# Decoder layer: scores and maxima ahead of the halves, turns and values' products in a run

## What was changed

TensorE now does all three score pieces before any turn: two pieces, six projection products, the third piece, three products. Then come the turns, and straight behind them the values' products; the other nine projection products follow. In heads 1 and 2 the third piece of turns joins the first two, in the bank that also holds v's turns (`misc`); in heads 0 and 3 it stays in the first piece's bank, behind three products. VectorE takes all maxima of a head before its halves of turned pieces. ScalarE does the exponentials ahead of the third piece's copy in heads 0 and 3, and behind the copies in heads 1 and 2. GpSimd makes the second head's bias ahead of its part of v. Three warming products at TensorE's start are left out.

```diff
--- before.py
+++ after.py
@@ -214,6 +214,12 @@
     score[2], flip[2] = score[0], flip[0]
     o_ps = banks[6]
     misc = banks[7]
+    AT_ONCE = (1, 2)
+
+    def flip_bank(j, k):
+
+        return misc if k == 2 and j in AT_ONCE else flip[k]
+
     o_parts = o_ps[:, 0:TB * VP * HD].rearrange("p (b x c) -> p b c x", b=TB, x=VP)
     misc_v = misc[:, :].rearrange("p (b h c) -> p b h c", b=TB, h=HG)
 
@@ -329,12 +335,14 @@
             if works(s, 0) and not (isinstance(s, int) and s == 0):
                 split_w(s, V)
             if has(s, -1):
+                make_bias((s - 1) * HG + 1, 1)
+            if has(s, -1):
 
                 pool.wait_ge(v_second_done, s)
                 nc.gpsimd.tensor_tensor(v[:, 1 - par, :, :, 2, :], v_rest[:, :, :, :],
                                         v[:, 1 - par, :, :, 1, :], ALU.subtract).then_inc(v_done, 1)
             if has(s, -1):
-                for j in range(1, HG):
+                for j in range(2, HG):
                     make_bias((s - 1) * HG + j, j % 2)
             split_late(s, 2)
             if works(s, 1):
@@ -407,24 +415,35 @@
                     act.wait_ge(att_flipped, s - 1)
                     wait(act, att_stored, (s - 2) * 16)
                     nc.scalar.activation(att_t[:, :], misc[:, :], ACT.Copy, scale=1.0 / PROB_UP).then_inc(att_t_done, 1)
+                def exponentials():
+                    top_of = (s - 1) * HG + j
+                    act.wait_ge(top_done, top_of + 1)
+                    if j == 0:
+                        wait(act, inv_done, (s - 2) * 2)
+                    for i in (3, 2, 0, 1):
+                        cols = probs[:, j % 2, BLOCK_AT[i]:BLOCK_AT[i] + P * (i + 1)]
+                        last = nc.scalar.activation(cols, cols, ACT.Exp, bias=neg_top[:, j % 2, i:i + 1],
+                                                    scale=scale, accum_out=sums[:, 1 - par, j, i:i + 1])
+                    last.then_inc(exp_done, 1)
+
+                if j == 1 and has(s, 0):
+                    qk_hi(s, Q)
                 if has(s, -1 if j else -2):
                     h = (s - 1) * HG + j - 1
                     for k, (lo, hi) in enumerate(PIECE_AT):
+                        if k == 2 and j not in AT_ONCE and has(s, -1):
+                            exponentials()
                         act.wait_ge(flipped, h * 3 + k + 1)
                         if k == 0:
 
                             wait(act, o_done, h - 1)
-                        nc.scalar.activation(pt_half[HI][:, (j - 1) % 2, lo:hi], flip[k][:, 0:hi - lo],
+                        nc.scalar.activation(pt_half[HI][:, (j - 1) % 2, lo:hi], flip_bank(j, k)[:, 0:hi - lo],
                                              ACT.Copy, scale=PROB_UP).then_inc(pt_hi_done, 1)
-                        if k == 0 and j == 1 and has(s, 0):
-                            qk_hi(s, Q)
                         if k == 1 and j == 0 and has(s, -1):
                             v_first(s, par)
                         if k == 2 and j == 0 and has(s, -1):
                             v_second(s, par)
                 else:
-                    if j == 1 and has(s, 0):
-                        qk_hi(s, Q)
                     if j == 0 and has(s, -1):
                         v_first(s, par)
                         v_second(s, par)
@@ -432,22 +451,12 @@
                     qk_hi(s, K)
                 if j == 2 and isinstance(s, int) and s >= UNITS:
                     early_out(s, K)
+                if has(s, -1) and (j in AT_ONCE or not has(s, -1 if j else -2)):
+                    exponentials()
                 if j == 2 and works(s, 1):
                     split_w(s + 1, Q)
                 if j == 3 and works(s, 1):
                     split_w(s + 1, K)
-                if has(s, -1):
-
-
-                    h = (s - 1) * HG + j
-                    act.wait_ge(top_done, h + 1)
-                    if j == 0:
-                        wait(act, inv_done, (s - 2) * 2)
-                    for i in (3, 2, 0, 1):
-                        cols = probs[:, j % 2, BLOCK_AT[i]:BLOCK_AT[i] + P * (i + 1)]
-                        last = nc.scalar.activation(cols, cols, ACT.Exp, bias=neg_top[:, j % 2, i:i + 1],
-                                                    scale=scale, accum_out=sums[:, 1 - par, j, i:i + 1])
-                    last.then_inc(exp_done, 1)
 
         def early_out(s, kind):
 
@@ -531,7 +540,7 @@
         def pt_lo(h, j, k):
             lo, hi = PIECE_AT[k]
             dve.wait_ge(pt_hi_done, h * 3 + k + 1)
-            nc.vector.scalar_tensor_tensor(out=pt_half[LO][:, (j - 1) % 2, lo:hi], in0=flip[k][:, 0:hi - lo],
+            nc.vector.scalar_tensor_tensor(out=pt_half[LO][:, (j - 1) % 2, lo:hi], in0=flip_bank(j, k)[:, 0:hi - lo],
                                            scalar=PROB_UP, in1=pt_half[HI][:, (j - 1) % 2, lo:hi],
                                            op0=ALU.mult, op1=ALU.subtract).then_inc(pt_done, 1)
 
@@ -573,10 +582,14 @@
                 if scores:
                     bias_scores(h, j, 0)
                     bias_scores(h, j, 1)
+                    bias_scores(h, j, 2)
+                    dve.wait_ge(biased, h * 3 + 3)
+                    nc.vector.tensor_scalar(neg_top[:, j % 2, :], top[:, j % 2, :], -scale, None,
+                                            ALU.mult).then_inc(top_done, 1)
+                if j == 1 and has(s, 0):
+                    qk_lo(s, par, Q)
                 if flips:
                     pt_lo(h - 1, j, 0)
-                if j == 1 and has(s, 0):
-                    qk_lo(s, par, Q)
                 if flips:
                     pt_lo(h - 1, j, 1)
                 if j == 0 and has(s, -1):
@@ -585,11 +598,6 @@
                     wait(dve, v_done, s - 1)
                     nc.vector.tensor_tensor(v_rest[:, :, :, :], misc_v, v[:, 1 - par, :, :, 0, :],
                                             ALU.subtract).then_inc(v_rest_done, 1)
-                if scores:
-                    bias_scores(h, j, 2)
-                    dve.wait_ge(biased, h * 3 + 3)
-                    nc.vector.tensor_scalar(neg_top[:, j % 2, :], top[:, j % 2, :], -scale, None,
-                                            ALU.mult).then_inc(top_done, 1)
                 if flips:
                     pt_lo(h - 1, j, 2)
                 if j == 2 and has(s, 0):
@@ -658,13 +666,14 @@
                                         stack[:, unit_par, j, 1, 0:width], start=True, stop=True)
             last.then_inc(scored, 1)
 
-        def flip_piece(h, slot, k):
+        def flip_piece(h, j, k):
             if k == 0:
                 pe.wait_ge(exp_done, h + 1)
-            wait(pe, pt_done, h * 3 + (1 if k == 2 else 0))
+            wait(pe, pt_done, h * 3 + (1 if k == 2 and j not in AT_ONCE else 0))
             lo, hi = PIECE_AT[k]
             for col in range(lo, hi, P):
-                last = nc.tensor.transpose(flip[k][:, col - lo:col - lo + P], probs[:, slot, col:col + P], ident)
+                last = nc.tensor.transpose(flip_bank(j, k)[:, col - lo:col - lo + P],
+                                           probs[:, (j - 1) % 2, col:col + P], ident)
             last.then_inc(flipped, 1)
 
         def step(s, par, batch):
@@ -691,19 +700,29 @@
                     score_piece(h, j, 1 - par, 1)
                 if not (isinstance(s, int) and s == 1 and j == 0):
                     project_next(6)
+                if scores:
+                    score_piece(h, j, 1 - par, 2)
+                if not (isinstance(s, int) and s == 1 and j == 0):
+                    project_next(3)
+
                 if j == 3 and has(s, -2):
 
                     pe.wait_ge(att_done, (s - 1) * 2)
                     pe.wait_ge(v_rest_done, min(s, UNITS) if isinstance(s, int) else s)
+                    if has(s, -1):
+                        pe.wait_ge(pt_done, (h - 2) * 3 + 3)
                     for b in range(TB):
                         last = nc.tensor.transpose(misc[:, P * b:P * b + P],
                                                    att[:, b, :, :].rearrange("p h c -> p (h c)"), ident)
                     last.then_inc(att_flipped, 1)
                 if flips:
-                    flip_piece(h - 1, (j - 1) % 2, 0)
-                    flip_piece(h - 1, (j - 1) % 2, 1)
-                if not (isinstance(s, int) and s == 1 and j == 0):
-                    project_next(3)
+                    flip_piece(h - 1, j, 0)
+                    flip_piece(h - 1, j, 1)
+                    if j in AT_ONCE:
+                        if j == 1:
+
+                            pe.wait_ge(v_rest_done, s)
+                        flip_piece(h - 1, j, 2)
                 if j == 0 and has(s, -1):
 
                     pe.wait_ge(v_t_done, s)
@@ -711,13 +730,6 @@
                     for b in range(TB):
                         last = nc.tensor.transpose(misc[:, P * b:P * b + P], v_t[:, P * b:P * b + P], ident)
```

(18 more changed lines are left out.)

## What the kernel has to compute

```python
def _L0_attn_ref(x, w_qkv, b_qkv, w_out, b_out):      # H = 32 heads of 32
    qkv = einsum('bsd,od->bso', x, w_qkv) + b_qkv
    q, k, v = split(qkv, 3, axis=-1)                   # each B, H, S, hd
    scores = einsum('bqhd,bkhd->bhqk', q, k) * scale + alibi
    scores = where(causal, scores, -1e9)
    attn = softmax(scores, axis=-1)
    out = einsum('bhqk,bkhd->bqhd', attn, v).reshape(B, S, D)
    return einsum('bsd,od->bso', out, w_out) + b_out

x = layernorm(x + _L0_attn_ref(x, ...))                # x: 2 x 512 x 1024, f32
x = layernorm(x + _L0_xattn_ref(x, ctx_4096, ...))     # ctx: 2 x 1024 x 1024
x = layernorm(x + _L0_ffn_ref(x, ...))                 # gated, 3584 wide, f16 weights
```

## Where the time went without the edit

| what | before |
|---|---|
| median of 3 runs | 1528.78 us (1528.12 to 1528.98) |
| the profiled execution's own time, its span | 1530.62 us, 1528.8 us |
| TensorE busy, whole span | 1511.6 us (99%) |
| VectorE busy, whole span | 669.1 us (44%) |
| ScalarE busy, whole span | 665.4 us (44%) |
| GpSimd busy, whole span | 354.7 us (23%) |
| busy in the 38 us from 344 to 382: TensorE, VectorE, ScalarE, GpSimd | 38.00, 27.17, 27.65, 19.63 us |
| granted TensorE clock of the run | 0.999 |
| TensorE's warming products | 1.50 to 6.99 us; the first real product at 7.08 us |

### Its profile

One profiled execution on the slowest core, in us unless ns is written; L12 is line 12 of the kernel. 1 busy time (PEld: TensorE's weight loads), 2 busy tenths in 40 slices (PEclk: granted clock), 3 DMA queues, 4 the chain that ended last, 5 costly groups with the idle time before them and its releaser, 6 DMA issues.

```text
span 1528.8 us, 24323 instructions
## 1 busy us (share of the span) xinstructions
PE 1511.6 (99%) x8342; PEld 1103.6 (72%) x8342; DVE 669.1 (44%) x1435; ACT 665.4 (44%) x1373; POOL 354.7 (23%) x257
## 2 busy tenths in 40 slices
PE   8999999999999999999999999999999999999998
PEld 6778888888888888888888885544468844444786
DVE  4777777777774638722133564321210042121012
ACT  5677777777885333223235432311123322111332
POOL 6445455455672333444100000000000000000000
PEclk9999999999999999999999999999999999999999
DMA  8456455464673422232232321222212214222122
GB/s 260 138 132 172 112 149 162 113 162 136 163 204 125 165 83 96 83 124 96 83 97 85 88 90 56 83 79 72 82 56 75 90 56 150 70 82 83 49 75 96
DMA packets 68375, 167.12 MB, mean 109 GB/s; under 512 B 10064, under 2 KB 10832, under 8 KB 68304
## 3 DMA queue, kind: packets, MB, share of 16 engines
q1 hardware_dynamic: 67728, 165.13, 35.9%
q10 hardware_dynamic: 576, 1.05, 0.2%
HBM read 124.19 MB, written 8.39 MB: 87 GB/s over the span
## 4 chain that ended last, share of the span: by engine, by line
PE 92%; ACT 2%; DVE 2%; issue 2%; DMA 1%; POOL 0%; SPq 0%; DVEq 0%; POOLq 0%; ACTq 0%
PE bank L1722 25%; PE bank L646 16%; PE bank L1133 14%; PE bank L1766 12%; PE bank L1433 11%; PE bank L667 4%; PE bank L734 3%; PE bank L657 2%; ACT probs L448 1%; PE bank L1778 1%; DMA x_raw<-in_x_t 1%; PE bank L1451 0%; PE bank L699 0%; DVE pt_lo L534 0%; PE bank L712 0%
## 5 line engine op out<-in xcount | busy, mean ns | idle before, releaser
L1722 PE MATMUL bank<-x2t_hi,gu 128*128 128x512 f16 x896 | 339.6, 379 | 0.0
L1722 PE MATMUL bank<-x2t_lo,gu 128*128 128x512 f16 x896 | 339.6, 379 | 0.0
L646 PE MATMUL bank<-t_hi,w_hi 128*128 128x512 f32 x408 | 174.9, 429 | 1.2 <-POOL w_lo L296 1.2
L1722 PEld LDWEIGHTS bank<-x2t_hi,gu 128*128 128x128 f16 x896 | 87.7, 98 | 105.5 <-issue 0.5
L1722 PEld LDWEIGHTS bank<-x2t_lo,gu 128*128 128x128 f16 x896 | 87.7, 98 | 105.1
L1766 PE MATMUL bank<-wd,h_hi 128*128 128x512 f32 x416 | 162.2, 390 | 0.0
L1766 PE MATMUL bank<-wd,h_lo 128*128 128x512 f32 x416 | 161.9, 389 | 0.0
L296 POOL TENSOR_TENSOR w_lo<-w_raw,w_hi 128x1024 fp32r<-128x1024 f32 x52 | 124.5, 2395 | 158.3 <-ACT w_hi L355 158.3
L646 PE MATMUL bank<-t_lo,w_hi 128*128 128x512 f32 x408 | 161.0, 395 | 0.0
L646 PE MATMUL bank<-t_hi,w_lo 128*128 128x512 f32 x408 | 160.3, 393 | 0.0
L448 ACT ACTIVATE probs<-probs,neg_top 128x512 f32<-128x512 f32 (+3 forms) x256 | 141.1, 554 | 12.3 <-DVE neg_top L591 12.2
(11 more groups left out here) (157 smaller groups left out, 2578.5 us busy)
## 6 DMA issues: line engine op xcount, KB each, us to landing
stack<-qk SPq DMA_DIRECT2D x256, 128.0 KB, 2.4
gu<-in_gate_up SPq DMA_DIRECT2D x56, 512.0 KB, 3.5
w_raw<-in_wqkv SPq DMA_DIRECT2D x46, 512.0 KB, 5.3
dw_raw<-in_dense SPq DMA_DIRECT2D x42, 512.0 KB, 3.5
ctx_raw<-in_ctx SPq DMA_DIRECT2D x64, 256.0 KB, 2.6
wd_raw<-in_down SPq DMA_DIRECT2D x56, 256.0 KB, 2.6
att_t_scratch<-att_t SPq DMA_DIRECT2D x16, 256.0 KB, 5.5
resid<-in_x SPq DMA_DIRECT2D x2, 2048.0 KB, 10.8
```

The lines of the kernel that those rows point to most:

```text
L646: last = nc.tensor.matmul(proj[(par + kind) % 2][:, :], w_half[a][:, kind, c, :], x_half[b][:, batch, c, :], start=(n % (3 * C) == 0), sto ...
L1722: last = nc.tensor.matmul(bank[:, :], gu[:, p, g, c, :], x2t_half[half][:, b, c, :], start=(c == 0 and half == HI), stop=(c == C - 1 and h ...
```

## Expected

It took TensorE to bound the attention stage: 2.15 us of waiting a unit, 15 times, 32 us, less 7 saved, and 1 for the warming products, came to plus 26 us, 1554 us, range 1528 to 1564.

## On the chip

Change in run time: +3.5%.

| | before | after |
|---|---|---|
| median | 1528.54 us (1528.12 to 1528.98) | 1583.52 us (1577.75 to 1583.87) |
| span of the profiled execution | 1528.8 us | 1582.1 us |
| granted TensorE clock of the run | 0.999 | 0.991 |

The change makes the kernel slower by 3.5%: ratio 1.0346, interval 1.0335 to 1.0357, or 55 us.

A forecast was written before the change was run, and what follows sets the result against it.

The forecast's parts named there:

- The wait that it named: Attention stage: TensorE waits 1.4 us from head 3 into head 0 and 0.75 into head 1, 2.15 us a unit.
- TensorE waits for VectorE's first maximum, because of the shared bank: Heads 0 and 3: TensorE's third score piece, only six products behind the first two, needs VectorE's first maximum, 0.77 us.
- The exponentials, now ahead of ScalarE's copy of the third piece of turns, are what makes VectorE late: Heads 0 and 3: ScalarE's exponentials, 2.2 us, precede the third copy; VectorE handles that piece before beginning the next head.
- The scaling of a pair of heads' outputs takes 0.80 us: VectorE, head 3 into head 0: reciprocal and scaling take 0.1 + 0.80 us ahead of the first maximum.
- the chain into head 0: From head 3's turns to head 0's: about 7.9 to 8.1 us, against about 6.6 us of TensorE's own work.
- the wait there 1.4 us: TensorE, head 3 into head 0: 1.4 us of the 2.15 us of waiting a unit, 15 times.
- 0.75 us of waiting in head 1: Head 0 to head 1: no scaling, v's copy of 0.6 added, TensorE turns v too; about 7.75 against 7.0 us.
- 7 us saved on TensorE's returns to the projection: TensorE after transposes: fewer slow returns to projection save at most 6 x 0.07 = 0.4 us a unit, 7 over 16 units.
- 1 us for the missing warming products: TensorE's start: leaving out the warming products may cost another 1 us.

## Review

### Why the prediction was right in direction and wrong in size

The prediction said slower, 1554 us with a range of 1528 to 1564; the kernel took 1583.5 us. The wait that it named did form, at the place that it named. What failed is the size: it took 0.80 us for VectorE's scaling, which took 2.46 us there, had no term for the clock, and subtracted 7 us that TensorE did not save.

**The main cause** is that TensorE's third score piece was moved up. It shares a bank with the first piece and cannot start before VectorE has taken the first maximum. Before, it started 3.56 to 4.00 us behind the first piece; changed, TensorE reaches it after 1.90 us. In head 0 of 13 units VectorE is 2.7 us later than that, and TensorE stands. With the third scores and their maximum moved up alone, in the kernel before, the time was 1579.5 us (ratio 1.0334). With the changed kernel's third scores and maximum put back late, and the exponentials behind the copies again, it was 1529.4 us (ratio 1.0006, not to be told from before); with the exponentials put back and the third scores still early, 1548.1 us. These runs moved TensorE's scores and VectorE's maximum together, so they show the pair as the cause; that the wait sits in front of TensorE's third scores is read from the traces.

Step by step:

- *TensorE waits for VectorE's first maximum, because of the shared bank.* Right: in head 0 TensorE idled 2.55 us, released by that maximum.
- *The exponentials, now ahead of ScalarE's copy of the third piece of turns, are what makes VectorE late.* Only a part, and not a needed one: putting them behind the copies took 35 of the 55 us away, but with the third scores moved up alone the kernel lost 51 us while the exponentials stood where they were. That the two losses are so close is chance; they fall on the heads differently (1.5 and 1.35 us in heads 0 and 1 there, 2.8 and 0.14 in the changed kernel). The prediction named the short distance between first and third scores, yet looked for one late-comer only. In the runs with early third scores the late-comer was that third copy, the scaling, the bias tile of GpSimd or, one wait further on, the first half of the turned pieces.
- *The scaling of a pair of heads' outputs takes 0.80 us, the chain into head 0 about 8 us, the wait there 1.4 us.* This is the term that was mis-sized most. 0.80 was the mean of a scaling of 0.42 us and one of 1.16. The longer one was already held up by GpSimd's split of weights, and how long it is held up depends on when it starts. Changed, it started 0.18 us after the split did and took 2.46 us. The third scores of head 0 came 2.7 us later than TensorE's own work would have them (4.61 us behind the first scores against 1.90). The other terms together were sized well: from head 3's turns to the third scores of head 0 it took 8.99 us (244.19 to 253.18) where its terms give 7.1, and the scaling's 1.66 us and 0.24 us in which the exponentials wait for the held-up negation make up the difference. With GpSimd's split cut in four instructions the scaling took 0.6 to 0.9 us, the idle was 0.97 us, and the kernel took 1548.0 us.
- *0.75 us of waiting in head 1.* Too much: head 1 took 6.85 us against 6.71. Head 3 lost 0.37 us (7.53 against 7.16), which was not foreseen: the negation of the maxima, held up for 2.36 us, delays the first half, and the third piece of turns waits for that.
- *No term for the clock.* After the idle of 2.55 us the granted clock fell in 8 of 13 units, to 0.60 for 3 us in the one at 254 us; such a unit took 32.4 us instead of 31.0. The clock's share varied between executions: those with a run clock of 0.991 took 1583.5 to 1583.9 us, the one with 0.995 took 1577.75.
- *7 us saved on TensorE's returns to the projection.* Too much: a head with joined turns took 6.67 to 6.68 us against 6.70 to 6.71. A return that is saved behind the turns is paid behind the values' products, where the first projection product takes 0.48 us (0.40 for the next). With the third scores put back late and the exponentials behind the copies, a unit took 27.6 us against 27.7, and the whole kernel gained nothing that the interval shows.
- *1 us for the missing warming products.* The 13th product started at 11.59 us instead of 10.44, 1.15 later. But the first score pieces started at 27.93 us against 29.63: the waits that TensorE had in that stretch before (0.40, 1.18 and 1.14 us) are gone, and they took the delay in.

By heads the sum closes: a unit in which the clock held grew by 2.79 (head 0) + 0.14 (head 1) + 0.37 (head 3) - 0.02 (head 2) = 3.3 us, and by 1.4 more where the clock fell. The 13 units with the idle make 43 us, the clock in 8 of them 11: 54 us, against 53.3 between the two profiled spans.

What stays open: the exponentials ahead of the copies with the third scores late, the joined turns in a kernel with GpSimd's old order, and TensorE's third scores early without VectorE's maximum were not tried. Why the clock fell in some units and not in others is not shown either.

### What to carry to other kernels

When an instruction is moved forward on the engine that sets the time, look at what it waits for and how long the wait's producer has, before and after. Here 3.56 to 4.00 us became 1.90, and delays of 1.2 and 1.4 us on the other engines, which had cost nothing in most units, turned into idle time, as did longer ones that the new order made. Putting the exponentials back or cutting GpSimd's split each gave 1548 us, and the two together 1556.6, with more idle behind GpSimd's late bias tile (1.41 us in head 1 against 0.55). And do not take the mean of a group whose instructions come in two lengths: ask what makes the long ones long, and whether the new order will meet it.

### What the hardware showed beside that

**VectorE was held up by GpSimd, and the profile shows it as a longer instruction, not as a wait.** The scaling (two operands in SBUF) took 0.42 us when alone, and 1.16, 2.35 or 2.46 us when it began during GpSimd's split of weights, ending about 0.3 us after the split's end each time. The negation of 4 columns took 0.17 us alone and 2.36 us beside it. Maxima, sums and halves, which read a bank, kept their lengths (largest maxima 684 against 686 ns, sums 549 against 557, large halves 684 against 685), and so did the reciprocal, which has one input, in SBUF (193 against 192). The Trainium skill, page "SBUF — State Buffer", section "Who interferes with whom", says that a VectorE instruction with two inputs in SBUF competes with a GpSimd instruction that reads SBUF, that `tensor_scalar`, the negation's kind, can too, in a mode that takes both of VectorE's port pairs, and that whichever is issued first has the shared ports for its whole length while the other is blocked. The trace agrees for the negation: 243.89 to 246.25 us against 243.86 to 246.22. Where two GpSimd splits followed each other (4.86 us together), the scaling got in after the first, and cutting GpSimd's instruction in four left the held-up instructions 0.6 to 0.9 us long, at the price of 0.4 us more GpSimd time for each weight (5.59 against 4.74 us for two).

**The same idle was followed by the lower clock in some units and not in others.** At 253 us, after an idle of 2.55 us, the pace fell from 0.23 to 0.43 us a product; at 158.79 us, after an idle of 2.56 us, it did not. The lower clock came in 8 of 13 such units, and the two kinds of unit differ by 1.4 us.
